# One-token LSTM sequences of three pairs as three fp32r passes instead of one fp32 product

**Profile.** One profiled execution on the slowest core, in us unless ns is written; L12 is line 12 of the kernel. 1 busy time (PEld: TensorE's weight loads), 2 busy tenths in 40 slices (PEclk: granted clock), 3 DMA queues, 4 the chain that ended last, 5 costly groups with the idle time before them and its releaser, 6 DMA issues.

```text
span 472.0 us, 10756 instructions
## 1 busy us (share of the span) xinstructions
PE 446.0 (94%) x3840; PEld 379.6 (80%) x3840; DVE 400.4 (85%) x909; ACT 381.1 (81%) x768; POOL 128.8 (27%) x173
## 2 busy tenths in 40 slices
PE   5698999999999999999999999999999999999961
PEld 3577788888888775988997789997689987799951
DVE  1989999999999799767888998879988889988774
ACT  2377898898898899989678788777998788987764
POOL 1358876544554216200000340001320002310004
PEclk9899999999999999999999999999999999999995
DMA  4323332232221110010000001000010001010012
GB/s 124 107 81 114 123 111 72 68 95 87 69 68 46 47 43 5 23 46 1 1 1 1 1 2 44 1 1 22 26 45 1 1 2 44 1 47 1 1 44 90
DMA packets 10851, 20.16 MB, mean 43 GB/s; under 512 B 1584, under 2 KB 2480, under 8 KB 10800
## 3 DMA queue, kind: packets, MB, share of 16 engines
q1 hardware_dynamic: 7632, 15.08, 10.0%
q10 hardware_dynamic: 3168, 4.41, 2.6%
HBM read 11.09 MB, written 4.19 MB: 32 GB/s over the span
## 4 chain that ended last, share of the span: by engine, by line
PE 83%; DVE 10%; issue 2%; ACT 2%; DMA 1%; POOL 0%; ACTq 0%; SPq 0%; DVEq 0%; POOLq 0%
PE psum L580 26%; PE psum L582 18%; PE psum L592 9%; PE psum L428 5%; PE psum L550 3%; PE psum L492 3%; PE psum L560 3%; PE psum L528 3%; PE psum L539 3%; PE psum L441 2%; PE psum L469 2%; PE psum L517 2%; DVE den L1248 2%; DVE pr L1239 2%; DVE mx L1233 2%
## 5 line engine op out<-in xcount | busy, mean ns | idle before, releaser
L353 ACT ACTIVATE k_or_gates<-psum,b_lstm 128x256 f32<-128x256 f32 (+2 forms) x312 | 159.1, 564 | 30.8 <-PE psum L582 19.4
L580 PE MATMUL psum<-h_split,w_hi 128*128 128x256 f32 (+2 forms) x576 | 149.8, 321 | 0.2 <-ACT k_or_gates L353 0.2
L580 PEld LDWEIGHTS psum<-h_split,w_hi 128*128 128x128 f32 x576 | 101.8, 188 | 9.3 <-issue 3.1
L582 PE MATMUL psum<-h_step_split,w_hi 128*128 128x256 f32 (+2 forms) x384 | 101.7, 327 | 1.9 <-DVE h_step_split L406 1.9
L580 PE MATMUL psum<-h_split,w_lo 128*128 128x256 f32 (+2 forms) x288 | 87.0, 306 | 0.0
L582 PEld LDWEIGHTS psum<-h_step_split,w_hi 128*128 128x128 f32 x384 | 66.6, 188 | 8.1 <-DVE h_step_split L406 2.9
L582 PE MATMUL psum<-h_step_split,w_lo 128*128 128x256 f32 (+2 forms) x192 | 58.9, 312 | 0.0
L361 ACT ACTIVATE tanh_c<-cell 128x512 f32<-128x512 f32 (+2 forms) x88 | 45.1, 514 | 16.2 <-DVE cell L384 8.5
L580 PEld LDWEIGHTS psum<-h_split,w_lo 128*128 128x128 f32 x288 | 54.3, 189 | 4.3 <-issue 3.1
L1683 POOL TENSOR_TENSOR h_split<-h_all,h_split 128x512 fp32r<-128x512 f32 x8 | 11.7, 1463 | 157.2 <-DVE h_split L406 157.2
L592 PE MATMUL psum<-h_cols,w_in 128*128 128x512 f32 x96 | 45.9, 593 | 0.0
(11 more groups left out here) (88 smaller groups left out, 827.1 us busy)
## 6 DMA issues: line engine op xcount, KB each, us to landing
xt<-x_cols SPq DMA_DIRECT2D x16, 256.0 KB, 2.7
xr<-x_rows SPq DMA_DIRECT2D x16, 256.0 KB, 3.0
x_rows<-x ACTq DMA_DIRECT2D x16, 256.0 KB, 2.6
out<-out_sb SPq DMA_DIRECT2D x7, 512.0 KB, 2.6
w_raw<-w_ih SPq DMA_DIRECT2D x3, 256.0 KB, 3.4
w_raw<-w_hh SPq DMA_DIRECT2D x3, 256.0 KB, 3.1
out<-out_sb SPq DMA_DIRECT2D x2, 256.0 KB, 2.0
adj_parts<-adj_in_parts SPq DMA_DIRECT2D x1, 256.0 KB, 3.8
```

The source lines that it names most:

```text
L353: nc.scalar.activation(gates[c][:, GATE[gate], 0:n], psum[:, BANK[c][GATE[gate]], 0:n], ACT.Tanh if gate == "G" else ACT.Sigmoid, bias=b_l ...
L580: return nc.tensor.matmul(shaped(bank, slot)[:, batches], weights, h_view(h_split[c][:, x_part], slot)[:, batches], **flags)
L582: return nc.tensor.matmul(bank, weights, h_step_split[c][:, x_part, 0:width(slot)], **flags)
```

**Old kernel.**

| what | value |
|---|---|
| time, median of 3 (range) | 474.18 us (474.06 to 474.37) |
| the profiled execution: own time, span | 473.87 us, 472.0 us |
| mean granted TensorE clock | 0.985 |
| TensorE busy, share of the span | 446.0 us, 94% |
| VectorE busy | 400.4 us, 85% |
| ScalarE busy | 381.1 us, 81% |
| GpSimd busy | 128.8 us, 27% |
| share of the chain that ended last: PE, DVE, ACT | 83%, 10%, 2% |
| share of that chain of line 592 (one token) | 9% |
| GpSimd, subtraction 128x512 (line 1683) | mean 1,463 ns |

**Computes.**

```python
def step(carry, x_t):
    h, c = carry
    g = x_t @ Wih.T + h @ Whh.T + bias
    i, f, gg, o = jnp.split(g, 4, axis=-1)
    c = sigmoid(f) * c + sigmoid(i) * tanh(gg)
    h = sigmoid(o) * tanh(c)
    return ((h, c), None)
...
for p in range(1, MAX_SKIP + 1):
    nw = Tv // p
    wins = h[:, :nw * p, :].reshape(Bv * nw, p, Hd)
    last = _lstm_last(Wih[p - 1], Whh[p - 1], bih[p - 1], bhh[p - 1], wins)
    idx = jnp.arange(nw) * p + (p - 1)
    h = h.at[:, idx, :].set(last.reshape(Bv, nw, Hd))
return h
```

**Modification.** The one-token products of pairs 1, 2 and 3 become three fp32r passes per gate. GpSimd makes the high and low parts of the weights once, behind the first phase, and the parts of h2 for pair i + 1 at the end of its work for pair i; for pair 1 they follow the split of the weights. Pair 0 keeps its float32 products.

```diff
+            w1_parts = sb("w1_parts", [D, 2, 4 * D], F32R, ctx)
+            h2_hi, h2_lo = s2("h2_hi", [D, 2, GW], F32R), s2("h2_lo", [D, 2, GW], F32R)
...
-                    pe.wait_ge(h2_ready, i * 4 + c * 2 + k + 1)
+                    if i == 0:
+                        pe.wait_ge(h2_ready, c * 2 + k + 1)
+                    else:
+                        pe.wait_ge(w1_split, 1)
+                        pe.wait_ge(h2_split[c], (i - 1) * 2 + k + 1)
                     for gate in order:
                         bank_free(c, i, k, gate)
-                        at = GATE[gate] * D
-                        nc.tensor.matmul(psum[:, BANK[c][GATE[gate]], 0:GW], w_in1[:, at:at + D],
-                                         h2_cols[:, pair_cols(i, c, k)], start=True, stop=True).then_inc(gate_mm[c], 1)
+                        at = slice(GATE[gate] * D, (GATE[gate] + 1) * D)
+                        to = psum[:, BANK[c][GATE[gate]], 0:GW]
+                        whole = h2_cols[:, pair_cols(i, c, k)]
+                        if i == 0:
+                            mm = nc.tensor.matmul(to, w_in1[:, at], whole, start=True, stop=True)
+                        else:
+                            nc.tensor.matmul(to, w1_parts[:, 0, at], h2_hi[c][:, k, :], start=True, stop=False)
+                            nc.tensor.matmul(to, w1_parts[:, 0, at], h2_lo[c][:, k, :], start=False, stop=False)
+                            mm = nc.tensor.matmul(to, w1_parts[:, 1, at], h2_hi[c][:, k, :], start=False, stop=True)
+                        mm.then_inc(gate_mm[c], 1)
...
+                def split_w1():
+
+                    pool.wait_ge(w1_in, 16)
+                    nc.gpsimd.tensor_copy(w1_parts[:, 0, :], w_in1[:]).then_inc(w1_hi_done, 1)
+                    pool.wait_ge(w1_hi_done, 1)
+                    nc.gpsimd.tensor_tensor(w1_parts[:, 1, :], w_in1[:], w1_parts[:, 0, :].bitcast(F32),
+                                            ALU.subtract).then_inc(w1_split, 1)
+
+                def split_h2(c, i):
+
+                    if later(i):
+                        return
+                    for k in range(2):
+                        h2 = h2_cols[:, pair_cols(i, c, k)]
+                        if i > 1:
+                            pool.wait_ge(hi_ready[c], (i - 1) * splits + 1 + k)
+                        nc.gpsimd.tensor_copy(h2_hi[c][:, k, :], h2).then_inc(h2_hi_done[c], 1)
+                        pool.wait_ge(h2_hi_done[c], (i - 1) * 2 + k + 1)
+                        nc.gpsimd.tensor_tensor(h2_lo[c][:, k, :], h2, h2_hi[c][:, k, :].bitcast(F32),
+                                                ALU.subtract).then_inc(h2_split[c], 1)
...
                 norm(15)
+                phase1_over(pool)
+                split_w1()
+                split_h2(0, 1)
+                split_h2(1, 1)
                 for i in range(1, n_pairs):
                     first_lo(0, i)
                     scales(0, slice(0, UB), i)
                     first_lo(1, i)
                     scales(1, slice(0, UB), i)
+                    split_h2(0, i + 1)
+                    split_h2(1, i + 1)
```

More of the change, by code:

```diff
@@ L292, in adjacent_residual_kernel @@
             out_sb = s2("out_sb", [D, 2, GW])
+            w1_parts = sb("w1_parts", [D, 2, 4 * D], F32R, ctx)
+            h2_hi, h2_lo = s2("h2_hi", [D, 2, GW], F32R), s2("h2_lo", [D, 2, GW], F32R)
+            w1_hi_done, w1_split = sem("w1_hi_done"), sem("w1_split")
+            h2_hi_done, h2_split = sems2("h2_hi_done"), sems2("h2_split")
             last_out_ready = sem("last_out_ready")
```

**After the run.** The edit cost 3.2% of the run time.

The kernel became slower: 488.82 us (median of 5, 487.55 to 490.23) against 474.06 us before (median of 5), ratio 1.0315 with a 95% interval of 1.0301 to 1.0328. That is 14.8 us more where 4.5 us less was forecast.

What follows compares the result with a forecast made beforehand. TensorE's sequence alone was taken to bound the handover from pair 0 to pair 1. 36 gates saving 0.16 us each gave 5.8 us; three quarters, 4.5 us, were counted, giving 469.7 us, range 467.8 to 472.2.

Steps and rivals of the forecast that it cites:

- TensorE's saving: One-token gates in three handovers: 0.70 us instead of 0.86 us each, 0.16 us saved per gate, 5.8 us for 36.
- GpSimd is idle, so nothing waits for the added work: GpSimd idle from 285 to 290 us; eight operations per pair under 12 us, parts due about a pair later.
- The strongest way to slower: GpSimd operations stretch VectorE's, delaying the hidden state: 6 us in pairs 1 and 2, ending about 475.4 us; chance 0.07.
- Three quarters of TensorE's saving arrives: In the handovers 4.5 us of 5.8 us arrives, the rest turning partly into waits for h, giving 469.7 us.
- VectorE's own work: VectorE, busy 4.67 and 4.90 of 5 us in the handover, leaves no room for a TensorE 8% faster.

**Why the prediction was wrong.**

The kernel took 488.82 us against 474.06 us. The main cause, shown: GpSimd's splits of h2 and of the weights hold up VectorE, whose products make the hidden state that TensorE waits for. With the splits alone, read by nobody, and the float32 products kept, the kernel took 489.67 us against 473.97 us, 15.7 us more. With each split replaced by a memset of the same output, which reads no SBUF, it took 473.70 us.

**TensorE's saving: right.** The forecast took 0.86 us for a gate's float32 product and 0.70 us for three fp32r passes. The passes take 0.68 us in the chain of the kernel after.

**GpSimd is idle, so nothing waits for the added work: this step failed.** GpSimd had the time (the eight operations for one pair took 9.5 us, from 288.00 to 297.46 us), the parts were ready more than 20 us before their first product, and no wait of TensorE for them shows in the trace after. But the forecast priced the work by GpSimd's own idle time, and it is VectorE that pays. Beside the splits VectorE's two-input operations on 336 columns took 1.50 to 1.61 us in place of 0.51 us, its casts 0.62 us in place of 0.34 us. VectorE was busy 417.1 us with the same 909 instructions that took 400.4 us before.

The Trainium skill has the rule, in "SBUF — State Buffer", section "SBUF: two separate sides": VectorE and GpSimd share a pair of ports that is "an exclusive lock, not a bandwidth split", held for a whole instruction, and a VectorE operation with two SBUF inputs contends only with a GpSimd operation that reads SBUF. The runs agree on both: about 1.1 us more beside a subtraction of 1.3 to 1.6 us, with an end 0.36 or 0.37 us behind the subtraction's, and nothing more beside a memset of 0.53 us (0.49 us for 336 columns).

The evidence was in the trace before, too: a VectorE product of 512 columns took 1.52 us at 259.35 us, while the old subtraction `first_lo` ran from 258.93 us; others of that shape took 0.69 us (timelines of the kernel before, GpSimd and then VectorE).

```profile
258.93 1.39 POOL L1683 TENSOR_TENSOR h_split<-h_all,h_split 128x512 fp32r<-128x512 f32 x1 [66.37 <-DVE h_split L406]
```

```profile
259.35 1.52 DVE L380 TENSOR_TENSOR cell<-k_or_gates 128x512 f32<-128x512 f32 x1 [0.16 <-ACT k_or_gates L353]
```

**The strongest way to slower: the right mechanism, mis-sized.** That GpSimd's work stretches VectorE's and so delays the hidden state was named, with 6 us of stretch on the path and a chance of 0.07 for slower. Its sum was off, too: 474.2 us less 5.8 us plus 6 us is 474.4 us, and not about 475.4 us. The splits alone cost 15.7 us. They run back to back, and from 288 to 298 us nearly each VectorE operation met one; these operations are a chain with ScalarE's tanh between them, so holds can add up one behind the other. At the end of one such chain TensorE had waited 3.05 us, and its granted clock went to 0.72 and then 0.50 in the two windows of 2 us that follow. Over these windows that is an estimated 1.6 us of TensorE time (2 x 0.28 + 2 x 0.50 us), part of the 4.3 us that this stretch of splits cost.

**Three quarters of TensorE's saving arrives: mis-sized.** With the passes on parts already made and no splits, the kernel took 472.48 us, 1.5 us less, where 4.5 us of 5.8 us were forecast. Much of the rest is lost to the same contention: with the handover faster, the old subtraction `first_lo` meets the product of h that TensorE needs next (1.48 us in place of 0.41 us). With that subtraction replaced by a memset the passes took 468.85 us, and they saved 0.9 to 1.5 us a pair in place of 0.3 or 0.4 us. The forecast blamed VectorE's own work; cutting its statistics as well brought 0.7 us more, hardly beyond the spread of the runs. With both cut, the passes gain 3.5 us of the 5.8 us over the float32 products in the same lighter kernel (468.12 against 471.63 us); what holds the rest is open.

**What to carry to other kernels.**

An idle GpSimd is no free place for elementwise work beside a VectorE near its limit: look up how long VectorE's two-input operations take while GpSimd reads SBUF, and multiply by the number that meet, before counting GpSimd's time as free. A cheap test is to add the work with nobody reading its result, and again as memsets: the pair tells the cost of the work from that of its effects. When a stage gets faster, old operations of another engine may fall on other instructions, and one that cost nothing before can then stand on the path.

**What the runs showed of the hardware.**

In the rows shown, the one that started later was slowed. GpSimd's subtraction of 128x512 took 1.28 or 1.29 us where it started ahead of VectorE's two-input operation, 1.62 or 1.63 us where one was under way (288 to 298 us of the kernel after), and 2.00 us beside two in a row (258.30 us, with the passes alone). VectorE's operation behind it ended 0.28 us after the subtraction for 256 columns, 0.36 or 0.37 us for 336 and 0.55 us for 512, against 0.41, 0.50 and 0.69 us alone. A memset of GpSimd left VectorE's two-input operations alone but held a cast (0.82 us in place of 0.43 us). An idle stretch of TensorE of 3.05 us was followed by a granted clock of 0.50, the lower of its two levels (1.2 GHz), while waits of 1.0 to 1.2 us in the first stretch of splits left it at 1.00.
